# Exponentials of an attention pair, sequence by sequence on ScalarE

**Trace summary.** One profiled execution on the slowest core, in us unless ns is written; L12 is line 12 of the kernel. 1 busy time (PEld: TensorE's weight loads), 2 busy tenths in 40 slices (PEclk: granted clock), 3 DMA queues, 4 the chain that ended last, 5 costly groups with the idle time before them and its releaser, 6 DMA issues.

```text
span 670.1 us, 28585 instructions
## 1 busy us (share of the span) xinstructions
PE 633.0 (94%) x9441; PEld 489.0 (73%) x9441; DVE 581.7 (87%) x2081; ACT 544.2 (81%) x1347; POOL 277.2 (41%) x603
## 2 busy tenths in 40 slices
PE   4599999999999999999999799999999999999996
PEld 3376777777777777777776587888888888888885
DVE  4668888888888888888887589999999999999997
ACT  0078888888888888888888998999998899999982
POOL 2435343444434344343455454434433444344321
PEclk9999999999999999999999999999999999999999
DMA  6211211111111111112100000000000000000001
GB/s 130 72 49 38 51 46 39 44 39 48 39 47 46 39 43 39 47 37 51 30 3 1 2 11 17 16 10 13 16 16 16 16 16 16 16 8 16 18 18 25
DMA packets 45538, 20.79 MB, mean 31 GB/s; under 512 B 40738, under 2 KB 41378, under 8 KB 45506
## 3 DMA queue, kind: packets, MB, share of 16 engines
q1 hardware_dynamic: 40626, 19.12, 11.5%
q10 hardware_dynamic: 4832, 1.12, 0.8%
q0 software_dynamic: 48, 0.13, 0.1%
HBM read 16.06 MB, written 4.29 MB: 30 GB/s over the span
## 4 chain that ended last, share of the span: by engine, by line
PE 73%; issue 10%; ACT 9%; DVE 3%; POOL 2%; DMA 1%; SPq 1%; ACTq 0%; DVEq 0%; POOLq 0%
PE psO L706 15%; PE psT L553 11%; PE psS L544 9%; PE psS L693 7%; ACT prob L834 7%; PE psO L566 6%; PE psT L693 5%; PE psM L635 5%; PE psM L645 5%; PE psM L605 2%; PE psM L578 2%; PE psM L591 2%; PE psM L719 1%; PE psM L714 1%; ACT probT L842 1%
## 5 line engine op out<-in xcount | busy, mean ns | idle before, releaser
L834 ACT ACTIVATE prob<-psS,nmax 128x128 f32<-128x128 f32 x512 | 145.2, 391 | 2.3 <-DVE nmax L1066 2.3
L706 PE MATMUL psO<-w_sb,hT 128*64 128x64 f32 x4096 | 133.9, 224 | 1.0 <-DVE prod L1147 0.8
L706 PEld LDWEIGHTS psO<-w_sb,hT 128*64 128x64 f32 x4096 | 124.8, 138 | 9.8 <-issue 1.1
L842 ACT COPY probT<-psT 128x512 f32<-128x512 f32 x128 | 79.6, 622 | 41.4 <-PE psT L553 41.4
L1066 DVE TENSOR_REDUCE nmax<-psS 128x4 f32<-128x512 f32 x128 | 84.8, 683 | 17.2 <-PE psS L544 17.1
L1157 DVE TENSOR_REDUCE yout<-prod 128x64 f32<-128x576 f32 x128 | 92.3, 742 | 0.0
L553 PE MATMUL psT<-ident,prob 128*128 128x128 f32 x512 | 83.8, 286 | 7.3 <-ACT prob L834 6.9
L1147 DVE TENSOR_TENSOR prod<-psO,wfull 128x512 f32<-128x512 f32 x128 | 87.8, 687 | 2.1 <-PE psO L706 2.0
L917 ACT ACTIVATE hT<-psT,b_sb 128x512 f32<-128x512 f32 x128 | 84.5, 690 | 0.0
L917 ACT ACTIVATE hT<-psS,b_sb 128x512 f32<-128x512 f32 x128 | 80.9, 689 | 3.2 <-PE psS L693 3.2
L566 PE MATMUL psO<-u,probT 128*64 128x65 f32 x2048 | 80.2, 225 | 2.8 <-ACT probT L842 1.1
(11 more groups left out here) (142 smaller groups left out, 1223.4 us busy)
## 6 DMA issues: line engine op xcount, KB each, us to landing
ids<-x_ids SPq DMA_DIRECT2D x32, 256.0 KB, 3.2
pe_rows<-table SPq DMA_DIRECT2D x128, 48.0 KB, 1.8
out<-yout SPq DMA_DIRECT2D x32, 128.0 KB, 1.9
qkv<-w_qkv ACTq DMA_DIRECT2D x2, 192.0 KB, 4.5
w_f<-w ACTq DMA_DIRECT2D x2, 128.0 KB
w_sb<-w ACTq DMA_DIRECT2D x1, 256.0 KB
b_diag<-b ACTq DMA_DIRECT2D x12, 2.0 KB
table<-emb_tab SPq DMA_DIRECT2D x1, 96.0 KB, 4.0
```

What stands on the lines that cost most here:

```text
L706: last = pe.matmul(Y[b % 2][t:t + 64].rearrange("p (c e) -> p e c", e=E)[:, e, :], hT[r][:, e, tok + t:tok + t + 64], w2_sb[:, e, :], star ...
L834: last = act.activation(prob[q][:, 2 * p + r, :], S[r][:, (2 * q + p) * T:(2 * q + p + 1) * T], ACT.Exp, bias=nmax[r][:, q, p:p + 1])
L842: act.copy(probT[q][:], PT[q][:].rearrange("p (h i) -> p h i", h=HEADS)).then_inc(s_pt, 1)
```

**Starting point.**

- time, median of 3 runs: 673.67 us (673.61 to 675.02)
- the profiled execution: its time, its span: 671.87 us, 670.1 us
- busy share of the span: TensorE, VectorE, ScalarE, GpSimd: 94%, 87%, 81%, 41%
- exponentials (line 834): 512, 145.2 us busy, mean 391 ns
- row maxima (line 1066): 128, 84.8 us busy, mean 683 ns
- one step of the attention stage, 205.30 to 215.97 us: 10.67 us; TensorE busy 10.38, VectorE 9.06, ScalarE 8.82

**Reference program.**

```python
def attn(x):                       # x: layer-normed rows, per sequence 128 x 64
    q, k, v = split(x @ w_qkv.T)   # 4 heads of 64
    dots = einsum('bhid,bhjd->bhij', q, k) * SCALE
    p = softmax(dots, axis=-1)
    out = einsum('bhij,bhjd->bhid', p, v)
    return out.reshape(b, n, 256) @ w_out.T + b_out
h = embed(ids); h = h + attn(layernorm(h)); h = h + experts(layernorm(h))
```

**Patch.** ScalarE's `exps` took bank r = 0 for both sequences and then bank r = 1 for both; a new function `exps_of` takes both banks of one sequence and then signals it. It is called in `step`; the calls of `exps` in the transition stay. In the first pair, four exponentials now stand ahead of `take_normalised` and four behind it, where six and two stood.

```diff
+            def exps_of(pair, q):
+
+                ge(act, pe_t, 2 * pair + q - 1)
+                for r in range(2):
+                    ge(act, s_nmax, 2 * pair + r + 1)
+                    for p in range(2):
+                        last = act.activation(prob[q][:, 2 * p + r, :], S[r][:, (2 * q + p) * T:(2 * q + p + 1) * T],
+                                              ACT.Exp, bias=nmax[r][:, q, p:p + 1])
+                last.then_inc(s_exp, 1)
+
...
                 if live(a):
-                    exps(2 * a, 0)
-                    exps(2 * a, 1, (0,))
+                    exps_of(2 * a, 0)
                 if live(k - 1):
                     take_normalised(k - 1, opp)
                 if live(a):
-                    exps(2 * a, 1, (1,))
+                    exps_of(2 * a, 1)
                     take_turned(4 * a, 0)
                 if live(k - 1):
                     take_keys(k - 1, opp)
                 if live(a):
                     take_turned(4 * a + 1, 1)
-                    exps(2 * a + 1, 0)
-                    exps(2 * a + 1, 1)
+                    exps_of(2 * a + 1, 0)
+                    exps_of(2 * a + 1, 1)
```

**Effect.** New time over old: 0.9933, so faster.

The changed kernel takes 667.74 us (667.09 to 669.95) against 672.73 us of the kernel before in the same comparison: a ratio of 0.9933, with a 95% interval of 0.9919 to 0.9947. It is faster by 0.67%, about 4.5 us; the span of the profiled execution went from 670.1 to 666.1 us. The executions of one kernel fall into two groups: of 29 of the kernel before, the 16 at a mean granted clock of 0.995 or more took 671.36 to 672.58 us (median 671.85) and the 13 at 0.991 or less 674.09 to 675.55, and of the changed kernel 8 took 667.09 to 667.95 and 2 took 669.29 to 669.95.

What follows compares the result with a forecast made beforehand. The prediction took VectorE's second-pair maxima, then six exponentials, to hold the next scores: of a 7.2 us ceiling over 30 steps, 0.03 us a step, 0.8 us in all, would remain, giving 672.9 us, range 668.5 to 676.5.

Steps and rivals of the forecast that it cites:

- the 0.24 us gap: First transposes of an attention step: TensorE idles 0.24 us behind ScalarE's sixth exponential, which the change can remove.
- VectorE's path to the second pair's maxima: Second pair: VectorE reaches these maxima by its own ordered work after the projection, unmoved by the earlier transposes.
- the third exponential has no slack against the second maxima: Second pair: third exponential, begun at 214.09, needs maxima ending at 214.07; six exponentials then end at 215.77, against 215.76 before.
- one of its rivals: Attention steps: with 0.1 us or more VectorE slack, 3 us come through, about 670.5 us; faster by over 0.2%: chance 0.36.
- The ceiling of 7.2 us: First transposes: TensorE can use only its 0.24 us a step, over 30 steps at most 7.2 us, about 666.5 us.
- The step that failed: Scores after the second pair: those starting at 215.90 wait for the last exponential, so the first half's win is mostly lost.
- only 0.03 us a step, 0.8 us in all: Attention steps: what was expected to remain of TensorE's win after waiting in front of the next scores.
- The strongest risk, 676.4 us: Second pair: maxima 0.60 us apart, two exponentials cover 0.51; 0.09 us a step lost; slower by over 0.2%: chance 0.30.

**Why the prediction was wrong.**

**The main cause of the outcome.** In the kernel before, TensorE's own path set the attention step of 10.675 us, with one visible gap in it: 0.24 us of idle time in front of the first transposes, which waited for ScalarE's sixth exponential. With the first pair taken sequence by sequence the transposes need only four, and the gap is gone (TensorE's idle time ahead of all transposes fell from 7.3 to 1.2 us). The step fell by 0.133 us and not by 0.24, because VectorE's path then set it: the time from the scores to the second pair's row maxima and on over the exponentials to the next scores, 10.54 us on average. Twenty-five steps, measured from end to end, gave 3.33 us of the 4.0 by which the span fell.

**What was right.** The prediction named the 0.24 us gap as what can be won, and said that VectorE's path to the second pair's maxima does not move with the earlier transposes and that the third exponential has no slack against the second maxima. All three held: that path starts the maxima 7.46 to 7.58 us after the scores in both kernels, the gap vanished, and the eight exponentials stretch from 2.18 to 2.26 us. It also named the case that came, as one of its rivals: if VectorE has 0.1 us or more of slack in most steps, about 3 us come through. The slack was 0.14 us; the prediction gave that case too little weight.

**What was mis-sized beside it.** The 0.24 us is TensorE's idle time in that row, not the distance to the sixth exponential as the prediction reads it; that is 0.13 us (208.00 + 1.67 = 209.67, to 209.80). The ceiling of 7.2 us that it drew from it was too low: from the products to the transposes, start to start, it was 1.39 us before and is 1.08 after, 0.3 us a step. With VectorE's path shortened as well, the step fell to 10.38 us, 0.29 below that of the kernel before.

**The step that failed.** The prediction said that the scores which start at 215.90 wait for the last of the second pair's exponentials, which ends at 215.76, and took these 0.14 us for the cost of handing over. From that it followed that the exponentials, held by VectorE, had hardly any room, and only 0.03 us a step, 0.8 us in all, would remain (an allowance that no row gives). But those scores were waiting for TensorE itself. One line of the timeline of before, not used in the prediction, shows it; it is the transposes in front of them:

```profile
215.32 0.66 PE L553 MATMUL psT<-ident,prob 128*128 128x128 f32 x4
```

They start 0.58 us ahead of the scores, as they do, within 0.01 us, one step earlier (204.64 and 205.23), where the exponentials end not 0.14 but 0.24 us early. A constant distance to TensorE's own work and a varying one to ScalarE's says which of the two was waited for. The chain of waits of the kernel before, read from 190 to 240 us, says the same: its scores follow the products and the transposes, and no exponential of a second pair is in it (it counts a matrix product from the end of the one before):

```profile
214.32 1.06 PE psM L645 x8
215.39 0.59 PE psT L553 x4
215.97 1.06 PE psS L544 x8
```

When the scores really wait for the exponentials, in the changed kernel, they start 0.05 us after them. So ScalarE's and VectorE's side had 0.09 and 0.19 us of slack in alternate steps, 0.14 on average; that, and not 0.03, is what came through.

**The sum with the right size.** Scores to the first maxima 7.46 or 7.56 us, two maxima 1.28, six exponentials behind them 1.70 with the start, 0.05 to the next scores: 10.49 or 10.59 us, mean 10.54. Measured: 10.49 and 10.59 in turn. Against 10.675, 0.133 us over 30 steps is 4.0 us. That the span fell by just as much is in part luck, for about 0.5 us of its fall lie in the attention stage's first step, which differs by up to 1.1 us between the traces.

**What shows that this is the cause.** The same piece of VectorE's work, 120 of the 128 columns of one relation tile, was moved from ahead of the second pair's maxima to behind them in both kernels. In the kernel before, the step stayed at 10.67 us; in the changed kernel it fell from 10.54 to 10.38 us and the time to 663.17 us. VectorE had slack before and sets the step after.

**The strongest risk, 676.4 us, did not come.** It was that the second maxima, 0.60 us behind the first, hold up exponentials that cover only 0.51 us. The stall is there, 0.08 us, but it fell into the slack: with the second pair alone changed the kernel took 673.06 us against 672.52, no difference.

**What the second pair's part gives.** With the first pair alone changed, the kernel took 670.01 us, only half the gain, at 10.61 us a step. There a second path of the old order held the step: the transposes in front of the scores need six exponentials. In the kernel before they started 0.07 and 0.16 us after the sixth (213.58 + 1.67 = 215.25, to 215.32, and 204.48 to 204.64 one step earlier), 0.05 us of it the handing over, so this path had only some 0.07 us of slack on average, and 0.065 us came through.

More room came from the place of a wait, which the prediction did not look at. In the old function the wait on the row maxima came first and the wait on the transposes second; in the compiled loop the first sits on a register instruction ahead of the exponential (ACTq in the chain below, of the kernel with the first pair alone changed) and only the second on the exponential:

```profile
211.63 0.69 DVE nmax L1075
212.32 0.02 issue
212.34 0.04 ACTq L63
212.38 0.05 issue
212.42 0.14 ACT prob L834
```

The second pair began 0.11 us after the maxima. With the two waits exchanged and the exponentials left by row half, it began 0.03 us after them, and the kernel took 667.85 us at 10.54 us a step, level with the full change. So the new order of the exponentials in the second pair is not needed for the missing half. Whether it would have been enough without the other place of the wait was not tried. The rows suggest that it would: with the second pair alone changed, exponentials that began 0.11 us after the first maxima still ended 1.69 us after the second ones (266.46 to 268.15), as in the changed kernel, and in the new order the transposes need only four of them. While TensorE's gap sets the step, neither is worth anything, as the 673.06 us with the second pair alone changed show.

The Trainium skill, Perfetto Trace Analysis, Per-engine timelines, says that a sequencer-only instruction waits in the sequencer itself, while an instruction of ScalarE or VectorE is pushed into a hardware wait queue after decoding and the sequencer goes on. The 0.07 us between the two orders agrees with that; the stages themselves are not in these traces.

**Left open.** Of the starting advantage of 0.87 us of the changed kernel, ahead of the periodic steps, what is not in the first step was not taken apart. The exchange of the two waits was not tried on the kernel before by itself, nor the new order of the second pair with the waits in the old order.

**What to carry to other kernels.**

Before an engine's start is put down to the last thing that ended ahead of it, compare the distances over several periods: the one that stays constant is the wait, the one that varies is slack, and that slack is what a removed gap can win until the next path sets the period. Add up each ring of waits (the waits and the work that lead from one period's start to the next); a gain is at most the difference between the longest ring and the second longest, not the length of the gap. Where an instruction has two waits and one of them is usually long met, try that one first and the late one last; in the one place where it was tried here it gave 0.07 us a step.

**What the runs showed of the hardware.**

- The place of a wait costs time: in the loop, an exponential whose late wait stood on the instruction ahead of it began 0.11 us after the maxima (212.31 to 212.42 with the first pair alone changed), and 0.03 to 0.04 us after them where the late wait was its own (211.18 to 211.21 with the two waits exchanged, 210.81 to 210.85 in the changed kernel).
- The hand-over from the last exponential to the first scores that wait for it takes 0.05 us (213.11 to 213.16, changed kernel).
